# Statistics of four early tiles on ScalarE, and a new order of the first steps

**Profiler page.** The page is one execution under the profiler, slowest core; times in us unless marked ns, Lnnn a source line. Parts: engine busy times, 40 slices in busy tenths (PEclk is TensorE's granted clock), DMA queues, the critical chain, the costliest instruction groups (busy, mean ns, idle before and its releaser), DMA issues.

```text
span 428.8 us, 7798 instructions
## 1 busy us (share of the span) xinstructions
PE 395.2 (92%) x2293; PEld 233.8 (55%) x2293; DVE 387.9 (90%) x803; ACT 324.8 (76%) x511; POOL 379.7 (89%) x215
## 2 busy tenths in 40 slices
PE   4568259999999999999999999999999999999996
PEld 3433035566656655555556665556555666666564
DVE  3797999999999999999999999999999998888675
ACT  2455557888788888888888888888788888888650
POOL 2566858899999999999999999999999999999952
PEclk9999587999999999999999999999999999999999
DMA  6902256679898787777778887777765556767642
GB/s 184 325 18 51 69 127 110 178 177 179 195 196 193 145 184 174 173 177 176 179 169 192 196 196 181 149 174 180 178 168 131 125 136 148 148 147 149 147 99 99
DMA packets 165396, 67.76 MB, mean 158 GB/s; under 512 B 131200, under 2 KB 165376, under 8 KB 165376
## 3 DMA queue, kind: packets, MB, share of 16 engines
q1 hardware_dynamic: 165376, 67.52, 67.7%
HBM read 18.22 MB, written 16.78 MB: 82 GB/s over the span
## 4 chain that ended last, share of the span: by engine, by line
PE 81%; DVE 13%; ACT 3%; DMA 1%; issue 1%; POOL 0%; SPq 0%; DVEq 0%; POOLq 0%; ACTq 0%
PE product L448 15%; PE product L450 15%; PE product L449 15%; PE result_bank L489 7%; PE result_bank L467 6%; PE result_bank L466 6%; PE result_bank L468 6%; PE result_bank L460 3%; PE turned L448 3%; PE turned L450 3%; PE turned L449 3%; DVE bn L1003 3%; DVE sums L1064 2%; DMA xs<-in_L_attn_hidden_states 1%; DVE z L1127 1%
## 5 line engine op out<-in xcount | busy, mean ns | idle before, releaser
L448 PE MATMUL product<-z_turned,w_hi 128*128 128x512 f16 x320 | 123.1, 385 | 9.8 <-ACT keys L649 9.0
L449 PE MATMUL product<-z_turned,w_hi 128*128 128x512 f16 x320 | 123.1, 385 | 0.0
L450 PE MATMUL product<-z_turned,w_lo 128*128 128x512 f16 x320 | 122.9, 384 | 0.0
L1064 DVE TENSOR_TENSOR_SCAN sums<-w,zero_bank 128x512 f32<-128x512 f32 x64 | 77.3, 1209 | 0.8 <-ACT w L642 0.8
L1078 DVE TENSOR_TENSOR_SCAN pooled<-keys,zero_bank 128x512 f32<-128x512 f32 x64 | 76.8, 1201 | 0.1
L855 POOL TENSOR_TENSOR keys<-keys,w 128x1024 f32<-128x1024 f32 x32 | 75.7, 2366 | 0.0
L466 PE MATMUL result_bank<-w_hi,d_turned 128*128 128x256 f16 x256 | 70.1, 274 | 0.0
L467 PE MATMUL result_bank<-w_hi,d_turned 128*128 128x256 f16 x256 | 70.0, 273 | 0.0
L468 PE MATMUL result_bank<-w_lo,d_turned 128*128 128x256 f16 x256 | 69.9, 273 | 0.0
L842 POOL TENSOR_TENSOR d_parts<-xd,d_parts 128x1024 f16<-128x1024 f32 x32 | 68.3, 2136 | 1.1 <-ACT d_parts L598 1.1
L675 ACT ACTIVATE z<-xs,z_bias,rs 128x256 f32 (+1 forms) x120 | 67.4, 589 | 2.1 <-DVE z_bias L1051 2.1
(11 more groups left out here) (109 smaller groups left out, 652.9 us busy)
## 6 DMA issues: line engine op xcount, KB each, us to landing
xs<-in_L_attn_hidden_states SPq DMA_DIRECT2D x32, 512.0 KB, 4.6
result<-xs SPq DMA_DIRECT2D x31, 512.0 KB, 4.8
d_turned<-d_parts SPq DMA_TRANSPOSE x32, 4.7
result<-xs SPq DMA_DIRECT2D x2, 256.0 KB, 2.2
z_turned<-z_parts SPq DMA_TRANSPOSE x30, 4.4
wka_nat<-in_L_attn_Wka SPq DMA_DIRECT2D x1, 256.0 KB, 2.9
w_nat<-in_L_attn_Wk SPq DMA_DIRECT2D x1, 256.0 KB, 3.1
w_nat<-in_L_ffn_weight SPq DMA_DIRECT2D x1, 256.0 KB, 6.0
```

Source lines behind the costliest of these rows:

```text
L448: pe.matmul(bank[:], w_hi[m][:, f, rows], turned[:, 0, :, f], start=(f == 0), stop=False)
L449: pe.matmul(bank[:], w_hi[m][:, f, rows], turned[:, 1, :, f], start=False, stop=False)
L450: last = pe.matmul(bank[:], w_lo[m][:, f, rows], turned[:, 0, :, f], start=False, stop=(f == H - 1))
L1064: dve.tensor_tensor_scan(sums[:, k % 2, h], w[:, k % 2, h], zeros, 0.0, ALU.add, ALU.add).then_inc(sum_done, 1)
```

**Timings so far.**

| | before |
|---|---|
| time, median of 3 | 430.67 us |
| time of the profiled execution, its span | 430.57 us, 428.8 us |
| TensorE (PE) busy | 395.2 us, 92% |
| VectorE (DVE) busy | 387.9 us, 90% |
| GpSimd (POOL) busy | 379.7 us, 89% |
| ScalarE (ACT) busy | 324.8 us, 76% |
| share of the chain that ended last | PE 81%, DVE 13%, ACT 3%, DMA 1% |

**Reference program.**

```python
xn = _layernorm(x)                                  # (x - mean) / sqrt(var + 1e-5)
# branch 1: attention by running sums
h = _layer_norm(xn, gamma, beta)
keys   = einsum('bsd,ed->bse', h, Wk) + bk
values = einsum('bsd,ed->bse', h, Wv) + bv
key_att = einsum('bsd,ed->bse', keys, Wka) + bka
keys_weight = exp(key_att / sqrt(256))
keys_weight = keys_weight / cumsum(keys_weight, axis=1)
attn = cumsum(keys_weight * keys, axis=1) * values
# branch 2: a linear layer on blocks of 32 values quantised to a 6-bit grid
xd = quantise(xn); wd = quantise(weight)            # scale = max(|block|) / 7.5
ffn = xd @ wd.T + bias
out = x + attn + ffn
```

**Modification.** ScalarE takes the statistics of tiles 2, 3, 6 and 7: a pass with an accumulated sum for each block of 256, a small scaling of the sums to means, a pass of squares with the mean as bias, and a small scaling of those to variances. They go, with the statistics of tiles 4 and 5 that VectorE still takes, to a buffer of their own. z of tile 2 is made by ScalarE and no longer by VectorE. Tile 1 is loaded ahead of the small bias transfers. In the first steps the calls of TensorE, ScalarE, GpSimd and VectorE stand in a new order; from step 2 on only the counts that VectorE waits for are changed.

```diff
--- before.py
+++ after.py
@@ -146,6 +146,10 @@
 
         xs = sb("xs", [P, X_RING, J, D])
         bn = sb("bn", [P, GROUP, J, 6])
+        x_sum = sb("x_sum", [P, GROUP * 2, J])
+        x_sq = sb("x_sq", [P, GROUP * 2, J])
+        early = sb("early_mean_var", [P, GROUP * 2, J, 2])
+        unused = sb("unused", [P, 2, J, D], F16)
         rad_ln = sb("rad_ln", [P, 2, GROUP, J])
         rad = sb("rad", [P, 2, GROUP, J])
         rs_guess = sb("rs_guess", [P, 2, GROUP, J])
@@ -202,6 +206,8 @@
         stored = [sem(f"stored{k}") for k in range(UNROLL)]
         bn_done = sem("bn_done")
         aggr_done = sem("aggr_done")
+        early_stat = sem("early_stat")
+        early_aggr = sem("early_aggr")
         rad_step = sem("rad_step")
         half_done = sem("half_done")
         lnr_done = sem("lnr_done")
@@ -310,11 +316,12 @@
                 sp.dma_start(row[:], src.rearrange("(a d) -> a d", a=1).broadcast_to((P, D))).then_inc(s_ln, 16)
             rows_in(w_nat[FFN], wf, s_w[FFN])
             rows_in(w_nat[VAL], wv, s_w[VAL])
+            load(1, 1, 1)
             sp.dma_start(bias_f32[:, 0], bf.rearrange("(a d) -> a d", a=1).broadcast_to((P, D))).then_inc(s_bias_in, 16)
             with nc.allow_non_contiguous_dma(reason="four bias columns, once"):
                 for m, src in enumerate((bka, bk, bv, bf)):
                     sp.dma_start(b_col[:, m, :], src.rearrange("(h p) -> p h", p=P)).then_inc(s_cols, 16)
-            for n in range(1, 8):
+            for n in range(2, 8):
                 if n >= UNROLL:
 
                     sp.wait_ge(x_in[n % UNROLL], 16)
@@ -541,21 +548,21 @@
 
                 if k == FIRST:
                     fold_weights()
-                    spread_top()
-                    fold_bias()
                 if k == -1:
                     turn_z(0)
                     turn_z(1)
                     turn_weights(ATT, G[1])
+                    spread_top()
+                    fold_bias()
+                if k == 0:
+
+                    score(0)
                     turn_weights(KEY, F[1])
-                if k == 0:
-
-                    score(0)
+                    score(1)
                     pe.wait_ge(s_coef, 1)
                     turn_weights(VAL, G[3])
-                    score(1)
+                    key(0)
                     turn_z(0)
-                    key(0)
                     pe.wait_ge(s_wlo[KEY], 1)
                     turn_weights(FFN, F[1])
                     turn_z(1)
@@ -621,11 +628,6 @@
                             wait(act, *z_landed(n, k))
                         copy(z_parts[:, k % 2, 0], z[:, k % 2], zhi_done)
 
-                def z_high_made():
-
-                    wait(act, z_done, 3)
-                    copy(z_parts[:, 0, 0], z[:, 0], zhi_done)
-
                 def d_high():
                     if runs(n, 0):
                         i = k % 2
@@ -659,6 +661,31 @@
                     if runs(n, 0):
                         wait(act, sum_done, 2 * n + 1 + h)
                         act.activation(sums[:, k % 2, h], sums[:, k % 2, h], ACT.Ln).then_inc(lns_done, 1)
+
+                def early_sums(t):
+
+                    act.wait_ge(x_in[t % UNROLL], 16 * (t // UNROLL) + 16)
+                    for j in range(J):
+                        ins = act.activation(unused[:, 0, j], xs[:, t, j], ACT.Identity, accum_out=x_sum[:, t, j:j + 1])
+                    ins.then_inc(early_stat, 1)
+
+                def early_means(t, made):
+
+                    act.wait_ge(early_stat, made)
+                    act.activation(early[:, t, :, 0], x_sum[:, t], ACT.Copy, scale=1.0 / D).then_inc(early_stat, 1)
+
+                def early_squares(t, made):
+
+                    act.wait_ge(early_stat, made)
+                    for j in range(J):
+                        ins = act.activation(unused[:, 1, j], xs[:, t, j], ACT.Square, scale=-1.0, bias=early[:, t, j, 0:1],
+                                             accum_out=x_sq[:, t, j:j + 1])
+                    ins.then_inc(early_stat, 1)
+
+                def early_variances(t, made):
+
+                    act.wait_ge(early_stat, made)
+                    act.activation(early[:, t, :, 1], x_sq[:, t], ACT.Copy, scale=1.0 / D).then_inc(early_stat, 1)
 
                 def share(h):
                     if runs(n, 0):
@@ -711,18 +738,26 @@
                     z_high_turned(0)
                     z_high_turned(1)
                     high(ATT, G[1])
+                    early_sums(2)
+                    early_means(2, 1)
                     guess()
+                    early_squares(2, 2)
+                    early_variances(2, 3)
                 if k == 0:
+                    weight(0)
                     high(KEY, F[1])
+                    weight(1)
                     sum_beta(VAL, 4)
-                    weight(0)
                     high(VAL, G[3])
-                    weight(1)
+                    early_sums(3)
+                    log_sum(0)
+                    take_keys(0)
+                    early_means(3, 5)
+                    share(0)
+                    early_squares(3, 6)
                     z_high_turned(0)
-                    log_sum(0)
                     log_sum(1)
-                    take_keys(0)
-                    share(0)
+                    early_variances(3, 7)
                     share(1)
                     high(FFN, F[1])
                     z_high_turned(1)
@@ -730,24 +765,35 @@
                     d_high()
                     guess()
                     bias_high()
-                    z_high_made()
+                    early_sums(6)
+                    normalise(0)
+                    normalise(1)
+                    normalise(2)
+                    normalise(3)
+                    early_means(6, 9)
+                    z_high()
                 if k == 1:
-                    d_high()
                     weight(0)
                     take_keys(0)
+                    early_squares(6, 10)
                     weight(1)
                     log_sum(0)
                     take_keys(1)
+                    d_high()
+                    share(0)
+                    early_variances(6, 11)
+                    log_sum(1)
+                    early_sums(7)
+                    share(1)
+                    take_value()
                     normalise(0)
                     normalise(1)
-                    log_sum(1)
-                    share(0)
-                    share(1)
-                    act.wait_ge(s_coef, 2)
-                    take_value()
                     normalise(2)
                     normalise(3)
+                    early_means(7, 13)
                     z_high()
+                    early_squares(7, 14)
+                    early_variances(7, 15)
                     guess()
                 if k > 1:
                     d_high()
@@ -873,8 +919,8 @@
                     normalise()
                     quantise(0)
                     dequantise(0)
+                    d_low(0)
                     split_bias()
-                    d_low(0)
                     quantise(1)
                     dequantise(1)
                 if k > 0:
@@ -1002,27 +1048,46 @@
                     for j in range(J):
                         dve.bn_stats(bn[:, r % GROUP, j, :], xs[:, q % X_RING, j]).then_inc(bn_done, 1)
 
+                def early_mean_var(t):
+
+                    wait(dve, bn_done, J * (t - 1))
+                    for j in range(J):
+                        dve.bn_aggr(early[:, t, j, :], bn[:, t % GROUP, j, :]).then_inc(early_aggr, 1)
+
                 def tile_mean_var(t=None):
                     if t is None and not runs(n, AHEAD):
                         return
                     q, r = (t, t) if t is not None else (n + AHEAD, (k + AHEAD) % GROUP)
                     if t is not None:
-                        wait(dve, bn_done, J * (q + 1))
+                        wait(dve, bn_done, J * (t + 1))
                     for j in range(J):
                         dve.bn_aggr(mean_var[:, r % GROUP, j, :], bn[:, r % GROUP, j, :]).then_inc(aggr_done, 1)
+
+                def means(k, lo, hi, what):
+
+                    if k in (0, 1):
+                        return early[:, (2, 4)[k]:(4, 8)[k], :, what]
+                    return mean_var[:, lo:hi, :, what]
 
                 def radicand(which):
                     if grouped(k) and runs(n, 3):
                         lo, hi = grouped(k)
                         c = groups_before(n, k)
                         if which == 0:
-                            wait(dve, aggr_done, J * (k + 3 if k < 0 else 4 if k == 0 else n + AHEAD + 1))
+                            if k < 0:
+                                wait(dve, aggr_done, J * (k + 3))
+                            elif k == 0:
+                                dve.wait_ge(early_stat, 8)
+                            elif k == 1:
+                                dve.wait_ge(early_stat, 16)
```

(114 more changed lines are left out.)

**Forecast.** VectorE bounds the first steps, then ScalarE becomes the limit; from about 80 us TensorE is never idle. 4.4 + 2 - 0.5 = 5.9 us gained, perhaps one more from TensorE's clock: 424.7 us, range 420.5 to 428.5.

**After the run.** Slower: a run takes 1.3% more time than it did.

The kernel with the change takes 436.24 us (median of four runs, 435.44 to 437.35), against 430.60 us before in the same comparison: a ratio of 1.0132, with an interval of 1.0113 to 1.015. It is slower by 5.6 us. The profiled execution is the slowest of the four, with 437.35 us and a span of 435.6; that of before has 430.57 and 428.8, so the traces lie 6.8 us apart. The kernel after was not among them, so a difference from its 436.24 us is one between chips; the kernel before differs by up to 0.3 us between them.

The account below looks back on a forecast made before the run.

Parts of the forecast that it names:

- VectorE is the limit of the first steps, and the change takes some 11 us off it: First steps, 40 to 70 us: VectorE the limit; 6.8 us of statistics overlap and 5.13 us of z removed, some 11.5 us.
- The gap of 13.7 us in ScalarE after 40 us takes up 9.3 us of new work, and 4.4 us come back: ScalarE after 40 us: 13.7 us idle against 9.3 us for tiles 6, 7 and z; at most 4.4 us come back.
- Waits in ScalarE's queue for a log or a share cost half a microsecond: ScalarE's queue: every log and share still waits for a VectorE scan, costing half a us.
- The way to the other side: ScalarE's in-order queue: 16.5 us of new work paid almost wholly in the chain, 433 us; chance of slower 0.05.
- The scores start 2 us sooner: First steps: tile 1 loaded before small transfers, weight scales behind the first z; scores start some 2 us sooner.
- Prices of the passes: ScalarE, per tile: 2 x 4 x 0.40 us for sums and squares, two scalings of about 0.2, 3.6 us in all.
- After 80 us nothing changes, so what the first steps gain or lose is kept: After 80 us, with TensorE never idle: nothing is changed, so the gain is kept to the end.

**Why the prediction was wrong.**

The kernel was forecast at 424.7 us and took 436.24, against 430.60 before. The main cause is one pair of calls in GpSimd's new order: the split of the bias row was put behind the low part of the first linear-layer tile, for which GpSimd waited 7.69 us. ScalarE then stood idle for 4.77 us until the split bias was there, with z of tile 2 behind it in its queue. With that pair alone put back the kernel took 430.45 us, so in the order as it was the pair is worth 5.8 us, as much as the whole loss of 5.6. In the profiled executions 4.6 us of this are the wait; another 2.0 are a small VectorE operation, the second radicand of tiles 4 to 7, that lasted 2.17 us beside a GpSimd operation and with the pair put back fell clear of it (0.16 us). The wait cost so much only because the low part itself came late, behind the log and the subtraction of the second half of tile 0: with these put back alone, and the bias split left late, the kernel took 431.50 us.

- **VectorE is the limit of the first steps, and the change takes some 11 us off it.** Right. Before the change VectorE held some 40 of the 50 us between 26 and 76 us in the chain that ended last, after it 11. Its busy time from 40 to 70 us fell from 28.0 to 17.1 us. It did not turn into time, because other waits became the last to end.
- **The gap of 13.7 us in ScalarE after 40 us takes up 9.3 us of new work, and 4.4 us come back.** This is the step that failed. It counted idle time and work as sums over 30 us and took for granted that the order would bring them together. The diff showed the new place of the bias split, but only the amounts were priced. From 40 to 50 us ScalarE was busy for 3.80 us, nearly what it was before (3.56), and the new work fell into the chain behind the gap, with 10.00 and 9.58 us busy in the next two windows. That ScalarE would become the limit was right: it held some 30 us of the chain between 26 and 76 us.
- **Waits in ScalarE's queue for a log or a share cost half a microsecond.** Far too small. In the new order the squares of tile 3 (1.97 us) and the copy of the turned z stand ahead of the second log on ScalarE, and the low part of z and a block maximum ahead of the subtraction on VectorE. TensorE waited 7.49 us for it, against 2.76 before. With the log and the subtraction put back ahead, and nothing else, the kernel took 431.50 us, 4.7 less; on top of the two other repairs (bias split first, and small operations with an operand in PSUM) the same edit was worth 3.6 us (429.68 to 426.04).
- **The way to the other side: passes ahead of what others wait for are paid in the chain, 433 us, with a chance of 0.05.** This rival named a part of what happened and was given too small a chance. 8.8 us of passes stood in the chain between 26 and 76 us, and with all 32 passes left out and the order kept the kernel took 430.49 us, 5.8 less. What it did not name is the order: even without the passes the kernel was no faster than before the change, and with all of them, in a mended order and with the operands mended, it took 426.04 us.
- **The scores start 2 us sooner.** Wrong: the first exponential began at 25.88 us against 25.86. The first transposes of z did come earlier (12.98 against 16.72 us), but the coefficients of the exponential now stand behind the roots of tile 1, and four small VectorE operations on the way lasted 1.27, 1.19, 0.98 and 0.90 us, where their like took 0.16 to 0.17 us before. Each of the four ended within 0.02 us of the end of a GpSimd operation beside it; before the change GpSimd was idle when they ran. No run took this step apart.
- **Prices of the passes.** A little low: a block's sum takes 0.40 us as assumed, but its square, which reads the mean as a bias, 0.49, so a tile costs about 1.6 + 2.0 us and its two scalings, some 3.9 us and not 3.6. The Trainium skill, ScalarE: Activation LUTs, in its section "What ACT_TABLE_LOAD costs", gives 186 ns + 0.833 ns an element for an operation with immediate scale and bias, and about 93 ns more for a pointer operand; for 256 elements that makes an estimate of 399 and 492 ns. The trace agrees, with 0.40 and 0.49 us.
- **Small VectorE operations cost what they did before.** Not priced at all. The statistics of tiles 2 to 7 moved from PSUM to SBUF, and two operations that read them, a radicand and z's offset, grew from 0.11 and 0.17 us to 2.17 and 1.20. With a PSUM operand for them and the order as it was after the change the kernel took 434.42 us, 1.8 less.
- **After 80 us nothing changes, so what the first steps gain or lose is kept.** Right: the roots of tiles 4 to 7 came 6.6 us later, and the span of the profiled execution grew by 6.8.

With bias split, log order and operands mended, and the same 32 passes on ScalarE, the kernel took 426.04 us, 4.4 less than the kernel before beside it. That ScalarE can carry this work at a gain is so shown. That this kernel comes within 1.3 us of the forecast does not confirm the forecast's sum: its 2 us of earlier scores are not in it (the first exponential starts at 26.06 us), and some of the nearness is luck.

**What to carry to other kernels.**

Idle time of an engine is room for new work only if the work stands where the gap is: engines take their queues in order, so walk each queue call by call, and ask of every call that was moved what it waits for and what stands behind it. A call whose inputs are ready (here a bias split of 3 us) belongs ahead of a call that waits, and a log or subtraction that gates another engine ahead of work that nobody needs yet. When a change moves work and order together, put the orders back one by one before judging the move, and then together, as their shares can overlap: here 5.8, 4.7 and 1.8 us alone, 10.2 together.

**What the runs showed of the hardware.**

The second radicand of tiles 4 to 7, a VectorE `tensor_scalar` of 128x16 values with its source in SBUF, lasted 2.17 us, because it stood beside a GpSimd operation until that ended; GpSimd itself lost nothing (2.13 us, as everywhere). Before the change the same operation read its source from PSUM and took 0.11 us, also with GpSimd at work beside it. Written as a `scalar_tensor_tensor` with a zero in PSUM as the second operand, its source still in SBUF, it took 0.16 us beside GpSimd; operand and operation changed together here. This is what the Trainium skill, SBUF — State Buffer, says under "Who interferes with whom": a `tensor_scalar` in a two-port mode contends with GpSimd for a shared pair of ports, and an operation with two SBUF inputs with a GpSimd operation that reads SBUF, while one with at most one SBUF input outside those modes does not; whoever issues first has the pair for the whole instruction, and the other is blocked. The trace agrees for both kinds, 2.17 us for the `tensor_scalar` and 1.20 us for z's offset with two SBUF inputs. At the offset the GpSimd operation had begun 0.94 us earlier; at the radicand the starts are 0.01 us apart, and the trace can't tell which was first. What this costs depends on where it falls: with the operands alone mended the kernel took 1.8 us less, and 0.8 less where the bias split had been put first, as the second radicand then fell between two GpSimd operations.

The kernel before the change had paid for the same thing. The 5.13 us in which VectorE made z of tile 2 are four operations of one shape, 0.40 us the shortest and 2.42 the longest, and GpSimd worked beside them from 42.92 to 47.18 us. The two long ones ended at 44.98 and 47.32 us, each some 0.15 us after a GpSimd operation (44.83, 47.18). So most of the 5.13 us that the forecast took off VectorE would be blocked time and not work: four times 0.40 is 1.6 us, an estimate, and no run took the two apart. ScalarE makes the same z in 2.06 us.

TensorE's clock was lower after its long waits. After the wait of 7.85 us the products that followed it in step 1 of the kernel after began 0.40 to 0.43 us apart, at the lower of the clock's two levels (1.2 GHz), and the mean granted clock from 50 to 60 us was 0.56; after a wait of 2.73 us, in the kernel with bias split, log order and operands mended, they followed 0.22 us apart, at 2.4 GHz, with a mean of 0.99 in the same ten microseconds. The length of the one wait does not settle it: in the kernel after a wait of 2.56 us, at 78.33 us, was followed 0.6 us later by products 0.43 us apart. These rows are of matmuls of the same shape:

```profile
55.63 0.61 PE L455 MATMUL product<-z_turned,w_hi 128*128 128x512 f16 x1 [7.85 <-ACT keys L651]
56.03 0.63 PE L456 MATMUL product<-z_turned,w_hi 128*128 128x512 f16 x1
```

```profile
54.65 0.39 PE L457 MATMUL product<-z_turned,w_hi 128*128 128x512 f16 x1 [2.73 <-DMA z_turned<-z_parts]
54.87 0.38 PE L458 MATMUL product<-z_turned,w_hi 128*128 128x512 f16 x1
```
